# Loading block owners into the vector engine's registers: two per even slot in place of eight in a row

**Profile.** The page is one execution under the profiler, slowest core; times in us unless marked ns, Lnnn a source line. Parts: engine busy times, 40 slices in busy tenths (PEclk is TensorE's granted clock), DMA queues, the critical chain, the costliest instruction groups (busy, mean ns, idle before and its releaser), DMA issues. The chain is left out here.

```text
span 2239.5 us, 35976 instructions
## 1 busy us (share of the span) xinstructions
PE 1750.0 (78%) x10623; PEld 1514.8 (68%) x10624; DVE 1121.0 (50%) x2473; ACT 742.1 (33%) x2330; POOL 930.4 (42%) x1044
## 2 busy tenths in 40 slices
PE   1857679957877999557999999706759399789993
PEld 1747657746776887457999999603435189779993
DVE  7577777777776555773333233157961621311112
ACT  0324345524344665302233233201212145334331
POOL 5287768774566777002333333203446200023331
PEclk9969889968898999658999999858975599889997
DMA  3123422342226434261111111163003100001113
GB/s 99 55 78 90 78 67 83 87 73 66 66 74 188 139 106 98 26 214 31 33 37 33 36 36 36 41 216 101 27 26 83 29 24 23 31 27 36 31 33 123
DMA packets 93029, 155.41 MB, mean 69 GB/s; under 512 B 19925, under 2 KB 67653, under 8 KB 92680
## 3 DMA queue, kind: packets, MB, share of 16 engines
q0 software_dynamic: 34368, 92.27, 16.1%
q1 hardware_dynamic: 56674, 60.14, 8.1%
q10 hardware_dynamic: 1894, 1.89, 0.3%
HBM read 127.99 MB, written 28.08 MB: 70 GB/s over the span
## 5 line engine op out<-in xcount | busy, mean ns | idle before, releaser
L508 POOL DMA_INDIRECT g_rows<-support,g_idx x488 | 560.7, 1149 | 236.4 <-issue 142.7
L945 PE MATMUL bank<-g_hot,g_rows 128*128 128x128 f32 x1952 | 307.6, 303 | 130.4 <-DVE g_acc L725 104.9
L945 PEld LDWEIGHTS bank<-g_hot,g_rows 128*128 128x128 f32 x1952 | 280.6, 214 | 159.9 <-issue 146.1
L725 DVE TENSOR_TENSOR g_acc<-g_acc,bank 128x256 f32 x488 | 204.9, 420 | 216.0 <-issue 93.8
L1253 ACT ACTIVATE ex_hs<-bank,ex_b 128x128 f32<-128x128 f32 x456 | 123.8, 383 | 324.7 <-PE bank L1177 324.7
L1177 PEld LDWEIGHTS bank<-ex_xt,ex_w 128*128 128x128 f32 x1824 | 213.8, 193 | 4.7 <-DVE ex_xt L1266 0.9
L1177 PE MATMUL bank<-ex_xt,ex_w 128*128 128x128 f32 x1824 | 214.4, 276 | 1.2 <-DVE ex_xt L1266 1.2
L1317 PE MATMUL bank<-ffn_w,ex_hs 128*128 x912 | 206.1, 379 | 0.0
L907 PE MATMUL bank<-ffn_w 128*128 128x272 f32 (+2 forms) x784 | 199.7, 402 | 4.4 <-ACT ffn_w L554 4.4
L546 ACT ACTIVATE g_hot<-g_hot,g_recw 128x128 f32<-128x128 f32 x488 | 158.4, 392 | 90.1 <-DVE g_hot L719 90.1
L1266 DVE COPY ex_xt<-bank 128x256 f32<-128x256 f32 x89 | 37.8, 425 | 299.6 <-PE bank L1302 299.6
(11 more groups left out here) (325 smaller groups left out, 2782.4 us busy)
## 6 DMA issues: line engine op xcount, KB each, us to landing
ffn_w<-in_f_w SPq DMA_DIRECT2D x16, 1024.0 KB, 11.9
f_wd<-in_f_wd SPq DMA_DIRECT2D x8, 1024.0 KB, 11.8
g_rows<-support,g_idx POOLq DMA_INDIRECT x488, 2.8
normed<-rt_xs SPq DMA_DIRECT2D x50, 128.0 KB, 1.7
cmb0y<-results SPq DMA_DIRECT2D x10, 640.0 KB, 10.0
graph<-pr_gr SPq DMA_DIRECT2D x25, 132.0 KB, 1.7
support<-g_td SPq DMA_DIRECT2D x25, 128.0 KB, 1.7
cmb1y<-results SPq DMA_DIRECT2D x5, 640.0 KB, 7.1
```

The costliest lines, as they stand in the source:

```text
L508: pool.indirect_dma_start(out=rows[j % RING][:, :], out_offset=None, in_=d.support, in_offset=bass.IndirectOffsetOnAxis(ap=idx[:, j:j + 1] ...
L725: dve.tensor_tensor(a, a, halves(out_bank[j % 6]), ALU.add).then_inc(s_add, 1)
L945: ins = pe.matmul(out_bank[j % 6][:, h * P:h * P + P], rows[j % RING][:, h * P:h * P + P], hot[j // EB % 3][:, j % EB, :], start=True, sto ...
```

**Old kernel.**

| What | Value |
|---|---|
| Time, median of 3 runs | 2242.11 us (2240.17 to 2247.44) |
| Time of the profiled execution | 2241.24 us |
| Its span in the profile | 2239.5 us |
| Adds of the blocks (L725), first and last start | 122.5 and 911.9 us |
| Adds of the blocks, busy | 204.9 us, 488 of them, 420 ns each |
| VectorE busy over the whole span | 1121.0 us (50%) |
| TensorE busy over the whole span | 1750.0 us (78%) |

**Reference program.**

```python
def _segment_sum(src, seg, n):
    return jax.ops.segment_sum(src, seg, n)
...
        AC = C @ A_h
        AD_plus_BC = D @ A_h + C @ B_h
        support = jnp.concatenate([AC, AD_plus_BC], axis=1)
        vals = support[edge_col] * edge_w[:, None]
        output = jax.ops.segment_sum(vals, edge_row, num_segments=N)
```

**Modification.** The load of eight owners is taken out of the branch of the adds. In its place, two owners are loaded one by one at the end of each even slot `j`, behind that slot's adds, one-hots and planned work. They are used two slots later. The number of owners loaded stays 488, and the adds and their waits stay as they were.

```diff
             owners = []
             for j in range(EBLK + 3):
                 if j >= 4 and j % 2 == 0:
-                    if j % EB == 4:
-                        _, owners = nc.values_load_multi_w_load_instructions(
-                            eowner[0:1, j - 4:j - 4 + EB], [mybir.EngineType.DVE], min_val=0, max_val=(T - 1) * P)
                     dve.wait_ge(s_sum, j - 2)
-                    add(j - 4, owners[(j - 4) % EB])
-                    add(j - 3, owners[(j - 3) % EB])
+                    add(j - 4, owners[0])
+                    add(j - 3, owners[1])
                 if j % EB == 0 and j + EB < EBLK:
                     equal(j // EB + 1)
                 for stage, i in at.get(j, ()):
...
+                if j % 2 == 0 and 2 <= j <= EBLK:
+                    owners = [dve.value_load(eowner[0:1, k:k + 1], min_val=0, max_val=(T - 1) * P) for k in (j - 2, j - 1)]
```

**After the run.** About level: a run takes 0.26% more time than it did.

The changed kernel takes 2250.10 us (median of 20 runs, 2244.37 to 2255.30) against 2242.75 us for the kernel before (20 runs beside it, 2240.10 to 2250.81). The ratio is 1.0026, with a 95% interval of 1.0017 to 1.0035: it is slower by 0.26%, about 7 us.

What follows compares the result with a forecast made beforehand. The prediction took VectorE, with unhidden register loads, to bound most of the loop and TensorE only from 720 us on. It summed 2242 + 14 for costlier loads - 10 for less TensorE starving to 2246 us, range 2228 to 2264.

Steps and rivals of the forecast that it cites:

- the 0.3% that was given 0.36: Whole kernel time: chance 0.36 for within 0.3% of before, against 0.27 for faster and 0.37 for slower by more.
- VectorE sets the pace in much of the loop, TensorE from 720 us on.: Block loop: VectorE, loads included, occupied about 97 of 100 us from 420 to 520 us; TensorE 98.9 busy from 720.
- where the prediction read its window: Block loop, 420 to 520 us: VectorE busy 75.8 us plus some 21 us of loads, TensorE 28 us idle.
- The loads are not hidden.: VectorE ahead of the add: loading begins when the datapath is drained, 3.06 us per group, up to 187 us over 61 groups.
- The change moves these loads and removes none: Owner loads in the loop: only moved; four pairs take 3.4 us against 3.06, some 0.37 us more per eight blocks.
- one load costs 0.37 us, each stop 0.12: VectorE's register loads: estimate from eight loads taking 3.06 us and a single load in a later stage leaving 0.49.
- Some 14 us are lost and 10 given back.: Loop: 14 us lost over about 38 VectorE-limited groups; some 10 us may return as TensorE no longer starves in one piece.

**Why the prediction was right on the side and wrong on the cause.**

The prediction was 2246 us (2228 to 2264) with slower as the likeliest by a little. Measured were 2250.1 us, 7.4 above the kernel before. The range holds, and a loss of 0.26% is within the 0.3% that was given 0.36. The steps behind it:

- **VectorE sets the pace in much of the loop, TensorE from 720 us on.** This held in the main. In the profiled executions the loop got 10.3 us longer; 11.3 were lost in the 13 groups of eight blocks that start between 504 and 696 us (kernel before), and nothing from there on. From 723 to 888 us eight blocks take about 10 us in either kernel. But ahead of 504 us, where the prediction read its window, VectorE is not alone: with the bounds checks left out each of its stops is 2.22 us shorter, and the groups there get only 0.54 us shorter, against 1.96 in those 13. Nor does TensorE's pace protect its stretch from long stops: with eight single loads in one stop, the last 20 groups got 2.12 us longer each, as much as the stop grew.
- **"The loads are not hidden."** This step failed. It was read from one gap of 3.06 us behind an instruction whose result the program awaits before the load. Behind three instructions, together some 2 us, that are not awaited, the same load of eight leaves only 1.22 us in the same trace: 1.84 us run while the datapath works.
- **"The change moves these loads and removes none", and one load costs 0.37 us, each stop 0.12.** This failed and is where the cause was missed. The number of owners stays, but one instruction that filled eight registers became eight that fill one each. The estimate mixed a single load, partly hidden behind 0.42 us of work, with a load of eight that was in full view. In full view one single load costs 0.67 us, two cost 1.29 us, and a further stop costs next to nothing. So the four pairs add over 2 us to eight blocks in full view, and not the 0.37 that the sum used.
- **Some 14 us are lost and 10 given back.** The sum came out near by chance, from a cost per load that was far too small and a loading that was taken as never hidden. The two sizes came out not far off all the same: the second load instruction of each pair costs 13 us of the kernel's time, and with one load of eight behind the slot's work the kernel took 2237.5 us, ratio 0.9967, a gain of some 7 us.

The main cause of the measured outcome is the form of the load. For eight owners the full cost of the loads, where nothing hides them, rises from 2.90 us (3.06 with the address of the next add) to four pairs of 1.29 us, 5.2 in all. With eight single loads in one stop at the old place the stop was 5.11 us and the kernel took 2368.0 us, 124 more than before: 61 groups times 2.05 us. Spreading the same single loads over four stops behind the slots' work takes nearly all of this back, to 2250.1, as the pieces run behind the datapath's work or fall into waits (which of the two was not told apart). What is left is the measured loss. The deciding run is the changed kernel with one load instruction per pair: 2236.7 us, ratio to before 0.9968 (0.9954 to 0.9981), so faster than before instead of slower. The extra load instruction costs about 0.1 us in each of 244 pairs, an estimated 24 us of VectorE's time, of which 13 reach the end.

What stays open: the first extra load instruction in a pair costs 0.11 us, where one in a stop of eight costs 0.29. No run tells these apart. Where the place gains its 0.33% is only indicated: each kernel was profiled once, and the difference is no larger than that between two executions of one kernel. In these traces the gain lies ahead of 504 us, where the kernels with loads behind the slots' work and without the change's pairs of single loads are 1.6 to 5.4 us ahead of the kernel before; in the 13 groups behind it they lose 5.1 to 6.8 us. Why one load behind every slot (2240.9 us) beats two behind every second one (2250.1) was not isolated either; smaller pieces that hide more fully fit, as behind an awaited instruction its stop is 0.67 us where that of the pair is 1.29. What sets the pace ahead of 504 us when VectorE's stops get shorter is not shown.

**What to carry to other kernels.**

When a batched register load is split, compare the instructions, not only the count of values: here one instruction for eight values and eight for one each differ by 2.05 us per eight. Don't infer from what a cut gives what an addition costs: 2.05 us more per stop cost all of it, 2.22 us less gave back little over a third. Price a load behind an instruction whose result is awaited, where all of it shows, and then place it behind long work that nobody awaits. If a loop is paced by an engine that loads registers, look at its bounds checks first: leaving them out where the values are bounded by construction brought 2.3% here, nine times what the change cost.

**What the runs showed of the hardware.**

- Each load instruction beyond the first in a stop of eight costs 0.29 us of VectorE's sequencer, with checks (5.11 against 3.06 us) or without (2.92 against 0.84). The Trainium skill, page "Runtime: NRT & Kernel Launch", section "Instruction fetch mechanics", gives a TENSOR_LOAD about 200 ns per register, even in bulk; the page speaks of loads from HBM. These loads come from the on-chip memory. By that figure a load of eight would take an estimated 1.6 us, while here one instruction filled eight registers, with the address of the next add, within 0.84 us; for these loads the measurement decides.
- The sixteen bounds checks of eight owners take 2.22 us (3.06 against 0.84), 0.14 us each, as much as five adds of 0.42 us.
- A register load runs while the datapath works off instructions that were handed to it earlier: one load of eight leaves 3.06 us behind an awaited instruction and 1.22 us behind some 2 us of work that nothing awaits.
- Sequencer work has no records and no busy time. It shows only as idle time of the next instruction, under "issue" or under an engine that had long been done: with eight single loads, a gap of 5.11 us is put down to TensorE's bank, although it is the same length as gaps put down to issue.
